# Retention attention and FP4 FFN: the attention's last tiles finished inside the FFN's first steps

**Profile.** One profiled execution on the slowest core, in us unless ns is written; L12 is line 12 of the kernel. 1 busy time (PEld: TensorE's weight loads), 2 busy tenths in 40 slices (PEclk: granted clock), 3 DMA queues, 4 the chain that ended last, 5 costly groups with the idle time before them and its releaser, 6 DMA issues.

```text
span 619.0 us, 13802 instructions
## 1 busy us (share of the span) xinstructions
PE 583.0 (94%) x4304; PEld 499.7 (81%) x4304; DVE 518.0 (84%) x1293; ACT 338.2 (55%) x834; POOL 226.3 (37%) x258
## 2 busy tenths in 40 slices
PE   7999999999999999999999787878999999999984
PEld 3788888788878888787878666767999999999984
DVE  6668788889889888988898767888888888888896
ACT  3356566675757666676757652413444545445442
POOL 2110123343433434343433205445454455444520
PEclk9999999999999999999999978987999999999998
DMA  7610111011011101100110000000000101010002
GB/s 208 205 44 10 52 52 36 19 51 51 6 44 51 42 8 51 51 25 25 51 34 10 17 11 1 0 2 0 1 19 17 35 2 35 1 36 17 18 19 85
DMA packets 24966, 22.30 MB, mean 36 GB/s; under 512 B 2009, under 2 KB 21858, under 8 KB 24930
## 3 DMA queue, kind: packets, MB, share of 16 engines
q1 hardware_dynamic: 24114, 20.27, 10.9%
q10 hardware_dynamic: 816, 1.57, 0.8%
HBM read 17.63 MB, written 4.20 MB: 35 GB/s over the span
## 4 chain that ended last, share of the span: by engine, by line
PE 48%; issue 17%; DVE 16%; ACT 12%; POOL 3%; DMA 2%; DVEq 1%; ACTq 0%; POOLq 0%
PE wide_banks L1291 24%; PE upd_y L1291 7%; ACT shared L441 5%; PE mixed L1291 5%; PE mixed L1354 3%; PE wide_banks L1464 3%; ACT shared L456 2%; PE mixed L1347 2%; ACT squares L433 2%; DVE stats L648 1%; DVE resid L644 1%; PE wide_banks L1338 1%; POOL shared L1259 1%; POOL shared L1264 1%; ACT x_rounder L403 1%
## 5 line engine op out<-in xcount | busy, mean ns | idle before, releaser
L1264 POOL TENSOR_TENSOR shared<-shared,h_scale 128x704 f32<-128x704 bf16 x31 | 43.0, 1389 | 84.7 <-DVE shared L814 84.7
L527 ACT ACTIVATE shared<-wide_banks 128x512 f32<-128x512 f32 x64 | 29.6, 463 | 80.1 <-PE wide_banks L1291 80.1
L441 ACT ACTIVATE shared<-opened,rstd 128x64 f32<-128x64 f32 x256 | 64.7, 335 | 13.5 <-DVE rstd L727 13.1
L1291 PE MATMUL wide_banks<-wgu_hi,xq_hi 128*128 128x512 f32 (+1 forms) x192 | 61.8, 404 | 9.0 <-DVE xq_lo L1015 9.0
L1291 PE MATMUL wide_banks<-win_hi,x_hi 128*128 128x512 f32 x192 | 67.9, 435 | 0.4 <-DVE shared L637 0.4
L1354 PEld LDWEIGHTS mixed<-shared 128*128 128x128 f32 x512 | 62.0, 192 | 2.8
L1354 PE MATMUL mixed<-shared 128*128 128x64 f32 x512 | 60.6, 271 | 0.0
L1291 PE MATMUL wide_banks<-win_hi,x_lo 128*128 128x512 f32 x192 | 60.4, 396 | 0.0
L1291 PE MATMUL wide_banks<-win_lo,x_hi 128*128 128x512 f32 x192 | 60.3, 395 | 0.0
L1215 POOL TENSOR_TENSOR x_lo<-xf,x_hi 128x256 fp32r<-128x256 f32 x32 | 23.8, 743 | 99.3 <-DVE rsq L712 50.0
L1259 POOL TENSOR_TENSOR shared<-shared,h_inv 128x704 f32<-128x704 f32 x31 | 43.1, 1392 | 44.5 <-DVE h_inv L805 44.5
(11 more groups left out here) (149 smaller groups left out, 1463.6 us busy)
## 6 DMA issues: line engine op xcount, KB each, us to landing
xf<-in_x_feat SPq DMA_DIRECT2D x32, 128.0 KB, 2.2
tab<-in_tables SPq DMA_DIRECT2D x16, 256.0 KB, 2.7
xt<-in_x_tok SPq DMA_DIRECT2D x32, 128.0 KB, 2.1
out<-x SPq DMA_DIRECT2D x32, 128.0 KB, 1.7
x<-in_w_in ACTq DMA_DIRECT2D x3, 512.0 KB, 5.4
w<-in_w_gu SPq DMA_DIRECT2D x1, 1408.0 KB, 8.4
w<-in_w_down SPq DMA_DIRECT2D x1, 704.0 KB, 9.6
wgu_lo<-pow_dram SPq DMA_DIRECT2D x1, 576.0 KB, 4.5
```

Source lines behind the costliest of these rows:

```text
L441: last = act.activation(gated[:, b, cols], opened[:, b, cols], ACT.Copy, scale=rstd[:, b, 1 + k:2 + k])
L527: act.activation(silu[:, cols[0]:cols[1]], proj[:, part, 0:cols[1] - cols[0]], ACT.Silu).then_inc(silu_done[part], 1)
L1264: pool.tensor_tensor(over_blocks(hq[:, b]), over_blocks(h_steps[:, b]), spread(h_fp4["scale"][:, b]), ALU.mult).then_inc(h_fp4["ready"], 1)
L1291: last = pe.matmul(dst, lhs, rhs, start=k == 0, stop=k == len(parts) - 1)
```

**Timings so far.**

| engine | busy us | share of the span | instructions |
|---|---|---|---|
| TensorE (PE) | 583.0 | 94% | 4304 |
| VectorE (DVE) | 518.0 | 84% | 1293 |
| ScalarE (ACT) | 338.2 | 55% | 834 |
| GpSimd (POOL) | 226.3 | 37% | 258 |

**Computes.**

```python
# attention: 8 heads, q and k 32 wide, v 64 wide
q, k, v = split(x @ w_qkv.T); q, k = xpos(q, k)
out = ((q @ k.T) * 32 ** -0.5 * decay_mask) @ v          # causal, per head
a = (silu(x @ w_gated.T) * normalise_each_head(out)) @ w_proj.T
x = layernorm(x + a)
# FFN: fp4() rounds blocks of 16 to the E2M1 grid with a scale of their own
h = silu(fp4(x) @ fp4(w_gate).T) * (fp4(x) @ fp4(w_up).T)  # 704 wide
x = layernorm(x + fp4(h) @ fp4(w_down).T)
```

**Change tried.** Each item changes an order or an engine; the arithmetic stays.

- The last attention step transposes only the six gate and up groups. The three down groups follow ahead of FFN steps 0, 1 and 2, into the `score` banks; turn_h of tile 0 waits for them, gate_up of step 0 no longer does.
- The last two tiles' heads are normalised by one GpSimd multiplication each in place of eight ScalarE operations each.
- The last three tiles' transposes, output projections and residual sums move from `finish` into the bodies of steps 0 to 3; the residuals go straight into `x1`, and their layernorm is one turn of the quad chain that the FFN's outputs use (steps 4 to 7).
- The quantisation of tiles 25 to 31 is spread: one or two operations of it on VectorE, ScalarE or GpSimd in each of steps 3 to 23.

The diff, cut to its core:

```diff
-        W_PARTS = [range(0, 3), range(3, 5), range(5, W_GROUPS)]
+        W_PARTS = [range(0, 3), range(3, 5), range(5, len(GU_GROUPS))]
...
+        def turned_in(group):
+
+            return proj[:, group % 3] if group < len(GU_GROUPS) else score[:, group % 2]
...
-                if b == 1 and tiles_of(n - 1):
+                if b == 1 and tiles_of(n - 1) and not (isinstance(n, int) and n == TILES - 1):
                     round_x_from(n - 1)
...
             def norm_out(n, slot, ready):
-                act.wait_ge(quad_ready, ready)
+                act.wait_ge(quad_ready, QUAD + ready)
                 act.activation(x1[:, n], x1[:, n], ACT.Identity, bias=quad["shift"][:, slot:slot + 1], scale=quad["rstd"][:, slot:slot + 1]).then_inc(out_ready, 1)
+
+            def norm_last_x1(n):
+                act.wait_ge(quad_ready, QUAD)
+                slot = n % QUAD
+                act.activation(x1[:, n], x1[:, n], ACT.Identity, bias=quad["shift"][:, slot:slot + 1], scale=quad["rstd"][:, slot:slot + 1]).then_inc(x1_ready, 1)
 
             def ffn_body(n, k):
                 b = k % 2
                 if valid(n):
                     open_ffn(n, 0)
-                if valid(n + 1):
+                if valid(n + 1) and n != 0:
                     split_xq(n + 1, 1 - b)
                 if valid(n - 3):
                     split_h(n - 3, 1 - b)
                 if valid(n):
                     open_ffn(n, 1)
+                if n == 0:
+                    split_xq(n + 1, 1 - b)
                 if valid(n - 1):
                     size_h(n - 1, 1 - b)
+                if n in (1, 2):
+                    copy_gatedT(TILES - LAG + n)
+                elif n == 3:
+                    norm_x1(TILES)
+                    round_x_from(TILES - 2)
+                elif n == 7:
+                    for t in range(TILES - LAG, TILES):
+                        norm_last_x1(t)
+                elif n in (9, 15, 21):
+                    round_x_from({9: TILES, 15: TILES + 2, 21: TILES + 4}[n])
...
             def finish(n):
-                if n < LAG:
-                    copy_gatedT(TILES - LAG + n)
-                if n < 2:
-                    normalise_heads(TILES - 2 + n, n)
                 if n == 0:
-                    norm_x1(TILES)
-                elif n == 2:
-                    round_x_from(TILES)
-                elif n == 4:
-                    norm_x1(TILES + 2)
-                elif n == 6:
-                    round_x_from(TILES + 2)
-                    norm_x1(TILES + 4)
-                    round_x_from(TILES + 4)
+                    copy_gatedT(TILES - LAG)
+                if n < W_GROUPS - len(GU_GROUPS):
+                    turn_weights(len(GU_GROUPS) + n)
...
+            def add_last_resid(n, b):
+                dve.wait_ge(y_done, n + 1)
+                dve.wait_ge(ld_xt[b], loads(n, b))
+                dve.tensor_tensor(x1[:, n], y, xt[:, b], ALU.add).then_inc(resid_done, 1)
+
+            def last_stats(n):
+                dve.wait_ge(resid_done, n + 1)
+                dve.bn_stats(stats2[:, n % QUAD], x1[:, n]).then_inc(resid_stats_done, 1)
...
-                if x:
+                if x and not (isinstance(n, int) and n == TILES - 1):
                     x_unit(n - 1)
                     x_exponent(n - 1)
...
             def quad_moments(last, slots):
-                dve.wait_ge(stats2_done, last + 1)
+                    dve.wait_ge(stats2_done, last + 1)
...
                 out, quant = valid(n - 5), valid(n - 1)
                 first = n - 2 * QUAD - k
-                chain = valid(first) and n < TILES
-                done = QUAD_STEPS // QUAD * first
+                chain = first >= -QUAD and n < TILES
+                slots = range(QUAD) if first >= 0 else range(QUAD - LAG, QUAD)
+                done = QUAD_STEPS // QUAD * (first + QUAD)
...
+                if n in (2, 3):
+                    add_last_resid(TILES - LAG + n - 1, b)
+                if valid(n + 1) and n != 0:
                     split_xq(n + 1, 1 - b)
                 if valid(n - 3):
                     split_h(n - 3, 1 - b)
+                if 0 <= n < W_GROUPS - len(GU_GROUPS):
+                    turn_weights(len(GU_GROUPS) + n)
                 if valid(n):
                     gate_up(n)
+                late_x(n, b)
...
+            def late_x(n, b):
+                if n == 0:
+                    split_xq(n + 1, 1 - b)
+                    add_last_resid(TILES - LAG, (TILES - LAG) % 2)
+                    last_stats(TILES - LAG)
+                elif n == 1:
+                    split_gated(TILES - LAG + 1)
+                elif n == 2:
+                    split_gated(TILES - LAG + 2)
+                    last_stats(TILES - LAG + 1)
+                elif n == 3:
+                    last_stats(TILES - LAG + 2)
+                    x_unit(TILES - 2)
+                    x_exponent(TILES - 2)
+                elif n in (6, 12, 18):
+                    x_max({6: TILES, 12: TILES + 2, 18: TILES + 4}[n])
+                elif n in (7, 13, 19):
+                    m = {7: TILES, 13: TILES + 2, 19: TILES + 4}[n]
+                    x_scale(m)
+                    x_inverse(m)
+                elif n in (8, 14, 20):
+                    x_unit({8: TILES, 14: TILES + 2, 20: TILES + 4}[n])
+                elif n in (9, 15, 21):
+                    x_exponent({9: TILES, 15: TILES + 2, 21: TILES + 4}[n])
...
             def finish(n):
                 if n == 0:
                     joint_chain(TILES)
-                if n < LAG:
-                    split_gated(TILES - LAG + n)
-                if n in (1, 2, 5):
-                    m = {1: TILES - 3, 2: TILES - 2, 5: TILES - 1}[n]
-                    add_resid(m, m % 2)
-                    resid_stats(m, m % 2)
-                    last_moments(m, m % 2)
-                if n == 1:
-                    x_max(TILES)
-                    quantise_x(TILES)
-                elif n == 3:
-                    joint_chain(TILES + 2)
-                elif n == 5:
-                    x_max(TILES + 2)
-                    quantise_x(TILES + 2)
-                    joint_chain(TILES + 4)
-                elif n == 6:
-                    x_max(TILES + 4)
-                    quantise_x(TILES + 4)
+                    split_gated(TILES - LAG)
...
+            def round_up(n):
                 unit, rounder = (x_fp4[k][:, 0, 0:width(n)] for k in ("unit", "rounder"))
                 pool.wait_ge(x_fp4["rounder_ready"], n - 2)
                 pool.tensor_tensor(unit, unit, rounder, ALU.add).then_inc(x_fp4["rounded"], 2)
+
+            def round_down(n):
+                unit, rounder = (x_fp4[k][:, 0, 0:width(n)] for k in ("unit", "rounder"))
                 pool.wait_ge(x_fp4["rounded"], n - 2)
                 pool.tensor_tensor(columns(steps_flat, n), unit, rounder, ALU.subtract).then_inc(x_fp4["ready"], 2)
...
+                if n in (4, 10, 16, 22):
+                    round_up({4: TILES - 2, 10: TILES, 16: TILES + 2, 22: TILES + 4}[n])
+                elif n in (5, 11, 17, 23):
+                    round_down({5: TILES - 2, 11: TILES, 17: TILES + 2, 23: TILES + 4}[n])
...
+            def normalise_last(n, b):
+                pool.wait_ge(rstd_ready, n + 2 - b)
+                pool.wait_ge(opened_ready, n + 1)
+                pool.wait_ge(gated_turned, n - 1)
+                pool.tensor_tensor(head_cols(gated[:, b]), head_cols(opened[:, b]),
+                                   rstd[:, b, 1:1 + HEADS].unsqueeze(2).to_broadcast([P, HEADS, DV]), ALU.mult).then_inc(last_gated, 1)
+
             def finish(n):
                 if n == 0:
-                    round_x1(TILES - 2)
-                elif n == 2:
-                    round_x1(TILES)
-                elif n == 6:
-                    round_x1(TILES + 2)
-                    round_x1(TILES + 4)
+                    normalise_last(TILES - 2, 0)
+                    normalise_last(TILES - 1, 1)
...
             def turn_gated(n, b):
-                pe.wait_ge(gated_ready, n + 1)
+                if isinstance(n, int) and n >= TILES - 2:
+                    pe.wait_ge(last_gated, n - (TILES - 2) + 1)
+                else:
+                    pe.wait_ge(gated_ready, n + 1)
                 if isinstance(n, int) and n >= TILES - LAG:
-                    pe.wait_ge(xq_lo_ready, n - (TILES - LAG) + 1)
+                    pe.wait_ge(xq_lo_ready, {TILES - 3: 1, TILES - 2: 3, TILES - 1: 4}[n])
...
-                need(pe, w_lo_ready, group - 2)
+                need(pe, w_lo_ready, group - 2 if group < len(GU_GROUPS) else group - 1 if group == W_GROUPS - 1 else 0)
...
                     pe.wait_ge(xq_lo_ready, n + 1)
                     if isinstance(n, int) and n == 0:
-                        pe.wait_ge(w_lo_ready, W_GROUPS)
+                        pe.wait_ge(w_lo_ready, len(GU_GROUPS))
...
             def turn_h(n, b):
                 pe.wait_ge(h_fp4["ready"], n + 1)
```

(69 more changed lines are left out.)

**Outcome.** Run time went down by 2.7%.

The changed kernel takes 604.35 us (median of 4 runs, 602.64 to 605.92) where the kernel before takes 621.21 us beside it: 16.9 us less, ratio 0.9732, 95% interval 0.9700 to 0.9764.

The account below looks back on a forecast made before the run. TensorE was taken to set the pace, fed badly by VectorE. Step 8 near 413 (18 us earlier at best), less 2 us on each of steps 1 to 3 and 2 us for late x operations: net about 10, 611.0 us, range 607.0 to 615.5.

Parts of the forecast that it names:

- The main mechanism: Last attention tiles to eighth FFN step: TensorE idles behind VectorE's work; removing this puts step 8 18 us earlier at best.
- 3 us for the earlier start of step 0: FFN step 0: needing only the gate and up weights, it should start about 3 us earlier.
- the allowance for stalls in steps 1 to 3: Steps 1 to 3: 2 us added on each, as split_gated makes VectorE wait for the end of TensorE's step.
- The sum: Start of step 8: 357.6 plus 28 us for steps 0 to 3 plus 27.3 for steps 4 to 7, near 413.
- the three output projections: Steps 0 to 3: three output projections of 1.9 us, counted in about 28 us of TensorE work.
- the late quantisation: Steps 6 to 21: 2 us for the spread x operations, each taking 0.4 to 0.7 us.
- VectorE's room: Steps 6 to 21: VectorE was said to have 0.8 us of room a step.

**Why the gain was larger than forecast.**

**The main mechanism was right.** The prediction said that TensorE stood idle ahead of step 0 for low parts that VectorE made behind the weight splits, and ahead of steps 6 and 7 behind the last x tiles' work on VectorE; that step 0 would start earlier and the other holes go; and that the spread quantisation would cost something later. The holes before steps 6 and 7 (4.12 and 2.73 us) are gone, the first eight FFN steps take 54.1 us in place of 71.1, and the later steps are slower. The hole ahead of step 0 went only in part: two waits for the weights' low parts (1.00 and 1.39 us) are gone, the one for the low part of the quantised x stayed (2.97 us, before 2.53).

**Main cause of the measured 16.9 us.** VectorE works in order, and before the change it met the last layernorm chains and quantisations as whole blocks between two FFN steps, up to 5.7 us long, ahead of xq_lo, the low part of the quantised x, which the next gate_up needs. One of these blocks also held a wait of 2.32 us for GpSimd, and everything ordered behind waited with it. With the blocks put back for the quantisation alone in the changed kernel it took 615.17 us, 10.8 more, and TensorE waited 9.3 us for xq_lo where it had waited 0.4. With the blocks made light in the kernel before (quantisation on 16 columns, chains of one operation) it took 609.03 us, 11.9 less. Either way the blocks are worth about two thirds of the gain. The idle times listed are not their whole price: behind them the granted clock fell. In the kernel before it was 0.83 from 410 to 420 us, with quantisation blocks put back 0.77, in the changed kernel 1.00; from 340 to 432 us it was 0.89 before and 0.98 after. Of TensorE's two clock levels, 1.2 and 2.4 GHz, the lower one was thus granted for part of those windows only; the matmuls that follow the holes of 4.12, 2.73 and 3.10 us are the ones that ran at it.

**The down weights** are the second part: with them transposed in the last attention step again the kernel took 606.91 us, 2.6 more. The prediction's 3 us for the earlier start of step 0 was good (3.5 us from the last scores, of which the weights account for 2.3).

**The last heads on GpSimd** are worth nothing that could be measured: 604.84 us with them on ScalarE.

**The rest** is 2.4 to 3.5 us if these parts add up, which no run shows. It would belong to the projections, residuals and layernorms moved into the steps, which were not put back alone. A hole of 2.5 us in step 2 before the change stayed at 2.3 us with the blocks light, and is gone in the changed kernel; that fits, but it is not a proof.

**The step that failed: the allowance for stalls in steps 1 to 3.** The sum came to step 8 at 413 us at best, and the trace has it at 412.93. From this the prediction took back 2 us for each of steps 1 to 3, because VectorE would have to wait for the end of TensorE's step to make the low part of the gated attention output (split_gated) and only then go on with h's quantisation. That wait did not occur:

```profile
369.87 0.89 DVE L1045 TENSOR_TENSOR shared<-wide_banks,shared 128x704 f32<-128x704 f32 x1 [0.91 <-PE wide_banks L1333]
370.77 0.69 DVE L1050 TENSOR_TENSOR gatedT_lo<-turn,gatedT_hi 128x512 fp32r<-128x512 f32 x1
...
377.30 0.89 DVE L1045 TENSOR_TENSOR shared<-wide_banks,shared 128x704 f32<-128x704 f32 x1
378.11 0.68 DVE L1050 TENSOR_TENSOR gatedT_lo<-turn,gatedT_hi 128x512 fp32r<-128x512 f32 x1
```

Both splits follow VectorE's product at once. It was TensorE that waited, 0.81 us for the second one, and nothing else is listed for it in steps 1 to 3. By the program TensorE takes nothing from h's quantisation until step 3 (the first turn_h), so there it could be late by a step at no cost.

That the sum met step 8 so exactly is luck, as its terms were off both ways. Step 0 began at 358.86 and not at 357.6 us. Steps 0 to 3 took 24.9 us with that stall, against 28 of TensorE work in the sum. A part of this is that the three output projections stood in it at 1.9 us each, which is what the lengths of their rows add up to (0.63, 0.64 and 0.64 us); the rows overlap, and from the start of one projection to the next instruction it is 1.4 us (371.77 to 373.20 in the changed kernel). Steps 4 to 7 took 29.2 us against 27.3. There VectorE sets the pace, with its products 7.1 to 7.9 us apart from step 3 on. Steps 5 to 7 are as long with the quantisation of tiles 27 to 31 light on all engines (7.30, 7.23 and 7.22 us), so this is not its price; which of VectorE's other operations makes it is open.

**The term that was too small: the late quantisation.** It was put at 2 us; from step 8 on the kernel gave back 3.9 us, and with that quantisation cut to 16 columns on all engines it took 601.05 us, 3.3 less. Two things were missed. The larger one: GpSimd's two roundings of each pair of tiles looked free, as GpSimd is busy for half of the time. Yet each holds up a VectorE operation that stands beside it, by up to 0.75 us: with those six roundings alone cut to 16 columns the kernel took 601.68 us, 2.7 less (by the traces 3.0 of the 3.9 us). The Trainium skill says so too (SBUF — State Buffer, Who interferes with whom): a VectorE instruction with two SBUF inputs contends with a GpSimd instruction that reads SBUF, and the second to issue is blocked until the first has finished. The trace agrees: a 128x4 operation of 0.15 us took 0.90 us and ended 0.02 us after GpSimd's.

The smaller one: VectorE's room was taken as 0.8 us a step from its busy share. But it has a hole of 0.47 us in each step, in which it waits for GpSimd's unit operation of h, which itself waits for VectorE's reciprocal. Its product in the changed kernel, two late steps without quantisation:

```profile
560.03 0.89 DVE L1045 TENSOR_TENSOR shared<-wide_banks,shared 128x704 f32<-128x704 f32 x1 [0.47 <-POOL shared L1294]
...
566.53 0.89 DVE L1045 TENSOR_TENSOR shared<-wide_banks,shared 128x704 f32<-128x704 f32 x1 [0.47 <-POOL shared L1294]
```

This loop through both engines takes 6.50 us where TensorE needs 6.86 (the step of the kernel before): 0.36 us of room, not 0.8. A step with one late operation of 0.68 us is 7.1 us long. By itself this cost little: with only GpSimd's roundings light TensorE's steps 8 to 10 took 7.1 to 7.3 us and those behind them 6.9, though VectorE's late operations stood in them, as VectorE caught up in the steps between. All of the late operations but GpSimd's roundings cost about 0.8 us by the traces.

The two errors have opposite signs. Between the profiles, 6 us too much were allowed for early stalls and 1.9 too little for the late quantisation: 4.1 of the 6.7 us by which the forecast fell short. Another 2.0 is that the medians are 16.9 us apart and the profiles 14.9; the rest is rounding.

**What to carry over.**

Where an in-order engine sits at the end of a short dependency of the busiest one, what counts is how much of its work, and which of its waits, stand in one piece ahead of that dependency: spreading the same operations over the steps gained 10.8 us net here, though the spread work was then not free (3.3 us). Read an engine's room from the length of its dependency loop, holes included, and ask of every operation added on another engine what it will stand beside. Before charging a stall to a step, look for the first instruction of the busiest engine that needs the late result; until it comes, being late costs nothing by itself. And count back-to-back matmul rows from start to start: their lengths overlap.

**What the runs showed of the hardware.**

- A small VectorE operation stretches from 0.15 to 0.90 us when a GpSimd tensor_tensor of 128x512 fp32 (1.27 us) has started ahead of it; beside the same operation on 16 columns (0.22 us) it keeps 0.15 us. It shows as the length of the VectorE instruction, not as a wait, so VectorE's busy share hides it: from 420 to 520 us it is 92.4 us of 100 both with GpSimd's late roundings cut and without, but TensorE stands for 0.13 us in place of 0.78.
- An idle TensorE pays twice: with the quantisation in blocks TensorE stood for 3.10 us until 408.54, and from 410 to 420 us it was granted a clock of 0.77; busy for all of these 10 us, it got through 51 matmuls. At full clock the changed kernel got through 68 in the same window, with 9.97 us busy. The two windows hold a somewhat different mix of matmuls; on the same shape, the rows of two 128x512 matmuls in the kernel before are 1.22 us long after the hole of 2.73 us and 0.62 us one step later.
